# Spreading keys and queries in one set of transfers, and loading weights on the other queue

## The chip, the cores and the metric

The kernel runs on the eight cores of one Trainium2 chip. Each core works on 8 of the 64 batch items and the cores exchange nothing. The metric is the device time in microseconds of the slowest core, of one launch. Five engines work side by side on a core: TensorE (PE), VectorE (DVE), ScalarE (ACT), GpSimd (POOL) and SyncE (SP). Each runs its own list of instructions in order and waits on semaphores. SyncE and ScalarE also issue the DMA transfers, each on a queue of its own.

## What is computed

One layer of cross-attention with 16 heads of 8 columns, and a mixture of 16 experts with a shared one, on tokens of 128 columns:

```python
def _L0_xattn_ref(q, kv, w_q, b_q, w_kv, b_kv, w_out, b_out):   # 16 heads of 8
    qp = (q @ w_q + b_q).reshape(B, Nq, H, D).transpose(0, 2, 1, 3)
    kvp = (kv @ w_kv + b_kv).reshape(B, Nkv, 2, H, D).transpose(2, 0, 3, 1, 4)
    attn = jnp.einsum('bhqd,bhkd->bhqk', qp, kvp[0]) * SCALE
    attn = jax.nn.softmax(attn, axis=-1)
    out = jnp.einsum('bhqk,bhkd->bhqd', attn, kvp[1])
    return out.transpose(0, 2, 1, 3).reshape(B, Nq, C) @ w_out + b_out

def _L0_ffn_ref(x, gate_w, ws_in, vs_in, ws_out, e_win, e_vin, e_wout):   # 16 experts, 4 chosen
    g = jax.nn.sigmoid(xf @ gate_w.T)
    topv, topi = jax.lax.top_k(g, K)
    combine = jnp.zeros_like(g).at[jnp.arange(T)[:, None], topi].add(topv / jnp.sum(topv, axis=-1, keepdims=True))
    h = silu(jnp.einsum('td,edh->eth', xf, e_win)) * jnp.einsum('td,edh->eth', xf, e_vin) * combine.T[:, :, None]
    return silu(xf @ ws_in) * (xf @ vs_in) @ ws_out + jnp.einsum('eth,ehd->td', h, e_wout)

x = x + _L0_xattn_ref(_layernorm(x), ctx_1024, ...)      # x: 64 x 128 x 128, ctx_1024: 64 x 77 x 128
x = x + _L0_ffn_ref(_layernorm(x), ...)
```

## The kernel before

Everything of a core's 8 items is kept on the chip. The work has two parts that overlap: attention, item by item, and the experts, in two groups of four items (512 tokens) with nine tiles of 128 hidden columns each, 18 pieces in all. The order of the instructions of each engine is written out by hand in five lists (PE_ORDER, ACT_ORDER, DVE_ORDER, SP_ORDER, POOL_ORDER); a word such as `score:4` calls the stage `score` with the number 4. Whatever stands behind a waiting stage in its list waits too.

One item n goes through attention like this. SyncE loads x and ctx (`load`, four pieces by LOADS). VectorE takes the statistics (`stats1`, `mean1`), GpSimd turns them into factors (`scale1`, which takes items in the groups of RS1, items 4 to 7 at once in scale1:3), ScalarE normalises (`norm1`). TensorE transposes context and tokens (`turn`), ScalarE copies them (`turned`), TensorE multiplies by the key and query weights (`project`) and later the value weights (`project_v`). The keys and queries are kept as a rounded high part and a low rest: ScalarE writes the high part (`high`), VectorE the low part (`low_qk`), both into qk_part, which has two buffers.

Then SyncE spreads them over partitions, so that four heads lie in one quarter of the columns: `spread_k` makes three transfers (high, low, high) into kp, 32 partitions each, and `spread_q` three into qa (high, high, low). Both wait for the low part of the item (lo_ok); spread_k also waits for kp to be free of item n-2 (kp has two buffers, qa four). GpSimd (VectorE for item 0) makes masked copies of the keys (`keys`, into kz). TensorE computes four score quarters (`score`:4n to 4n+3, which wait for the masked keys and for the queries' transfers), VectorE takes maxima (`part_max`), TensorE and ScalarE put them into qa (`turn_max`, `maxima`), TensorE computes the shifted scores transposed (`shifted`:3n to 3n+2), ScalarE the exponentials (`expo`), TensorE the weighted values (`attend`). The rest is the division, the output projection (`turn_heads`, `normalise`, `turn_normal`, `project_out`), the residual and the second norm.

`warm:0` is a dummy matmul into an unused bank. It stands in PE_ORDER wherever the list's maker had TensorE wait, 33 times.

The expert weights are three blocks of 576 KB (win, vin, wout). ScalarE issues them in three transfers (`load_w`:0 to 2) behind turned:1, turned:2 and turned:2. The 320 KB matrix that picks an expert's gate for its hidden columns comes in a fourth (`load_w`:3); it lands in th and ScalarE rounds it into pick (`round_pick`). ScalarE and VectorE split the weights in a high and a low part (`split_high`, `split_low`).

The output bias goes through TensorE once (`bias_rows`, `output_bias`) and is added to x_s by GpSimd (`with_bias`). The waits that matter here:

```python
            def spread_q(n):                                   # SyncE
                sp.wait_ge(lo_ok, n + 1)
...
            def high(n):                                       # ScalarE
                if n >= 2:
                    act.wait_ge(k_in[n % 2], 48 * (n // 2))
                    act.wait_ge(q_in[n % 2], 48 * (n // 2))
...
            def score(i):                                      # TensorE
                if u == 0:
                    pe.wait_ge(kz_ok, n + 1)
                    pe.wait_ge(q_in[n % 2], 48 * (n // 2 + 1))
```

## Time and profile before

| | us |
|---|---|
| median of three runs | 124.13 (122.99 to 129.35) |
| profiled execution | 122.58 |
| its span on the slowest core (core 0) | 120.8 |
| spans of the eight cores | 112.6 to 120.8 |
| TensorE busy, core 0 | 106.2 (88%) |
| ScalarE busy | 77.1 (64%) |
| VectorE busy | 70.6 (58%) |
| GpSimd busy | 65.2 (54%) |
| DMA | 6.93 MB, 57 GB/s over the span |

The profile is of one execution. Its span runs from the first to the last instruction of a core; the profiled execution's own time is 1.8 us longer. "Granted clock" is the share of TensorE's full clock that it was given. The 40 slices are 3.02 us each. A row of a timeline has the start, the duration, the engine, the line in the kernel, the operation, what it writes and reads, how many of them, and in brackets the idle time of the engine ahead of it and what ended it.

### The profile page before, as it was taken

What the parts mean: (1) busy time and instruction counts of PE and PEld (TensorE: products, weight loads), DVE (VectorE), ACT (ScalarE), POOL (GpSimd) and SP (SyncE); (2) the same over time, 40 slices, a digit from 0 to 9 for tenths busy, and PEclk for the clock granted to TensorE, in tenths of its full rate; (3) what the DMA queues carried; (4) which work ended last, traced back from release to release, by engine and by line L of the source; (5) the groups of instructions that cost most, each with busy time, mean ns of one, the idle gap of its engine ahead of it and who ended that gap; (6) DMA issues with size and microseconds to landing.
All of it is one profiled execution on the core that took longest, in us unless ns stands there. A gap on an engine that the chain in (4) does not pass through costs nothing.

```text
span 120.8 us, 2439 instructions; the slowest of 8 cores (112.6 to 120.8 us)
## 1 busy us (share of the span) xinstructions
PE 106.2 (88%) x814; PEld 89.3 (74%) x814; DVE 70.6 (58%) x204; ACT 77.1 (64%) x184; POOL 65.2 (54%) x93
## 2 busy tenths in 40 slices
PE   3779999109999899999999999999998999999980
PEld 3559998109889888898887777788875888888850
DVE  4143745004419796784549979586559756778521
ACT  2431666105679999999968996658698625566520
POOL 8557298004850779477854043467447741958800
PEclk9999999955579999999999999999999999999998
DMA  3983739970311212211200000000000000002002
GB/s 90 195 229 103 211 77 221 260 133 18 90 24 29 80 34 80 71 46 49 60 5 0 0 5 0 3 0 3 0 5 0 0 0 0 0 0 87 0 0 87
DMA packets 14203, 6.93 MB, mean 57 GB/s; under 512 B 4128, under 2 KB 14112, under 8 KB 14192
## 3 DMA queue, kind: packets, MB, share of 16 engines
q1 hardware_dynamic: 10160, 4.21, 13.6%
q10 hardware_dynamic: 4032, 2.58, 8.8%
q8 instruction: 6, 0.10, 0.3%
q14 instruction: 5, 0.04, 0.1%
HBM read 3.63 MB, written 0.52 MB: 34 GB/s over the span
## 4 chain that ended last, share of the span: by engine, by line
PE 67%; ACT 12%; issue 10%; DMA 4%; DVE 3%; POOL 1%; SPq 1%; DVEq 0%; ACTq 0%; POOLq 0%
PE acc_ps L810 6%; PE back L907 6%; PE exp_ps L888 5%; DMA x_s<-in_x 4%; PE acc_ps L1005 3%; PE acc_ps L1007 3%; PE acc_ps L1006 3%; PE comb_ps L888 3%; ACT pT L556 3%; PE score_ps L863 2%; PE comb_ps L989 2%; PE front L837 2%; PE vin_ps L863 2%; PE front L846 2%; PE hin_ps L972 2%
## 5 line engine op out<-in xcount | busy, mean ns | idle before, releaser
L469 POOL TENSOR_TENSOR hid_lo<-hid,hid_hi 128x512 fp32r<-128x512 f32 x17 | 21.8, 1298 | 16.9 <-ACT hid_hi L604 16.9
L370 POOL TENSOR_TENSOR kz<-kp,ident_s 100x1024 fp32r<-100x1024 f32 (+1 forms) x14 | 16.9, 1229 | 15.1 <-DMA kp<-qk_part 15.0
L669 DVE TENSOR_REDUCE mx<-score_ps 128x4 f32<-128x312 f32 x20 | 9.5, 476 | 17.1 <-PE score_ps L864 16.9
L810 PE MATMUL acc_ps<-mx 128*128 128x128 f32 x66 | 14.1, 350 | 1.9 <-POOL mx L418 1.9
L604 ACT CAST hid_hi<-hid 128x512 fp32r<-128x512 f32 x18 | 10.8, 620 | 5.9 <-DVE hid L779 5.3
L810 PEld LDWEIGHTS acc_ps<-mx 128*128 128x128 f32 x66 | 12.1, 258 | 1.9 <-POOL mx L418 1.9
L863 PE MATMUL score_ps<-kz,qa 96*128 96x256 f32 x20 | 7.6, 381 | 5.9 <-issue 5.8
L556 ACT ACTIVATE pT<-exp_ps 128x512 f32<-128x512 f32 (+1 forms) x15 | 9.0, 598 | 3.3 <-PE exp_ps L888 3.2
L888 PE MATMUL exp_ps<-qa,kz 100*128 100x128 f32 (+1 forms) x60 | 9.2, 279 | 0.3
L907 PE MATMUL back<-pT,vz 128*32 128x128 f32 x256 | 9.4, 291 | 0.0
L863 PEld LDWEIGHTS score_ps<-kz,qa 96*128 96x128 f32 x20 | 4.0, 201 | 6.6 <-issue 6.4
L509 ACT ACTIVATE qk_part<-front,qkv_s 128x128 fp32r<-128x128 f32 (+1 forms) x13 | 3.9, 348 | 7.1 <-DMA qa<-qk_part 6.0
L888 PEld LDWEIGHTS exp_ps<-qa,kz 100*128 100x128 f32 (+1 forms) x60 | 7.6, 185 | 1.1 <-ACT pT L556 0.9
L907 PEld LDWEIGHTS back<-pT,vz 128*32 128x32 f32 x256 | 7.2, 117 | 1.6 <-issue 1.2
L779 DVE TENSOR_TENSOR hid<-hid,comb_ps 128x512 f32<-128x512 f32 x10 | 6.8, 678 | 1.1 <-PE comb_ps L989 0.9
L1005 PE MATMUL acc_ps<-hid_hi,wout_hi 128*128 128x512 f32 x18 | 7.3, 407 | 0.0
L774 DVE TENSOR_TENSOR hid<-ga,vin_ps 128x512 f32<-128x512 f32 x7 | 4.8, 685 | 4.0 <-PE vin_ps L974 1.8
L1007 PE MATMUL acc_ps<-hid_hi,wout_lo 128*128 128x512 f32 x18 | 7.1, 395 | 0.0
L1006 PE MATMUL acc_ps<-hid_lo,wout_hi 128*128 128x512 f32 x18 | 7.1, 395 | 0.0
L545 ACT CAST qa<-hin_ps 4x128 fp32r<-4x128 f32 x24 | 6.2, 257 | 0.5 <-PE hin_ps L872 0.2
L597 ACT ACTIVATE ga<-front 128x512 f32<-128x512 f32 x7 | 4.2, 602 | 3.5 <-PE front L974 3.5
L774 DVE TENSOR_TENSOR hid<-ga,back 128x512 f32<-128x512 f32 x7 | 4.8, 684 | 2.0 <-PE back L974 1.3
(192 smaller groups left out, 303.2 us busy)
## 6 DMA issues: line engine op xcount, KB each, us to landing
qa<-qk_part SPq DMA_DIRECT2D x24, 64.0 KB, 3.1
kp<-qk_part SPq DMA_DIRECT2D x24, 43.0 KB, 2.0
win_f<-in_win ACTq DMA_DIRECT2D x1, 576.0 KB, 4.7
vin_f<-in_vin ACTq DMA_DIRECT2D x1, 576.0 KB, 8.3
wout_f<-in_wout ACTq DMA_DIRECT2D x1, 576.0 KB, 11.0
th<-in_pick ACTq DMA_DIRECT2D x1, 320.0 KB, 9.3
...
```

Source lines behind the costliest of these rows:

```text
L370: last = eng.tensor_tensor(kz[:, n % 4, :, c0:c0 + QUART * w].rearrange("p u (l k) -> p u l k", l=QUART), kp[:, n % 2, :, k0:k0 + w].bitca ...
L469: pool.tensor_tensor(hid_lo[:, s, :], hid[:, s, :], hid_hi[:, s, :].bitcast(F32), ALU.subtract).then_inc(pool_lo_ok, 1)
L556: act.activation(pT[rows, n % 2, 4 * c:4 * c + 4, :], exp_bank(n, c)[rows, :].rearrange("p (t q) -> p t q", t=4), ACT.Exp, scale=SCALE).th ...
L604: nc.scalar.copy(hid_hi[:, s, :], hid[:, s, :]).then_inc(hid_hi_ok, 1)
L774: dve.tensor_tensor(hid[:, q % HBUF, :], ga[:, q % GBUF, :], vin_bank(q)[:, :], ALU.mult).then_inc(hv_ok, 1)
L810: pe.matmul(acc_ps[:, c:c + TOK], ident if n else zeros, ident if n else zeros, start=True, stop=True)
L863: pe.matmul(by_head[:, :, 0:MAIN], qa[0:PARTS, s, u, :], kz[0:PARTS, s, u, 0:KM], start=True, stop=True)
L888: last = pe.matmul(exp_bank(n, c)[0:w, 128 * t:128 * t + 128], kz[:, s, u, c0:c0 + w], qa[:, s, u, :], start=True, stop=True)
L907: last = pe.matmul(pv_ps[VC * g:VC * g + VC, TOK * half:TOK * half + TOK], vz[:, s4, PAIRS * tail + t, :], pT[:, s, 8 + t // 2 if tail els ...
L1005: pe.matmul(acc_ps[:, :], wout_hi[:, w], hid_hi[:, s, :], start=(p == 0), stop=False, skip_group_check=True)
L1006: pe.matmul(acc_ps[:, :], wout_hi[:, w], hid_lo[:, s, :], start=False, stop=False, skip_group_check=True)
L1007: pe.matmul(acc_ps[:, :], wout_lo[:, w], hid_hi[:, s, :], start=False, stop=(p == HT - 1), skip_group_check=True).then_inc(wout_mm, 1)
```

## The change

Keys and queries of an item lie side by side in one tile kq (kp and qa are views of it), with four buffers for both. qk_part has four parts of 128 columns (high keys, low keys, high queries, low queries), the keys padded from 86 to 128 columns with zeros that GpSimd writes once. An item from 1 on is spread in three transfers of 128 KB: `spread_high` (high keys with high queries) as soon as ScalarE's high part is there, and two in `spread_low` behind VectorE's low part. Item 0 keeps its six transfers. `keys` waits for all three. The expert weights and out_w are issued by SyncE, the expert weights in two pieces each (five and four tiles), between the spreads. The gate matrix isn't loaded: a mask of 16 columns (`chosen`) comes with the identity, and VectorE copies it out to 1024 columns (`round_pick`). x and ctx come in five pieces. All five lists are new; warm:0 stands 29 times.

```diff
+FIRST_PART = 5
-LOADS = ((0, 1), (1, 2), (2, 4), (4, 8))
+LOADS = ((0, 1), (1, 2), (2, 4), (4, 6), (6, 8))
...
 PE_ORDER = """
-warm:0 warm:0 warm:0 first_turn_k:0 warm:0 first_project_k:0 warm:0 warm:0 turn:0 output_bias:0 project:0 turn:1
-warm:0 warm:0 warm:0 warm:0 project:1 project_v:0 warm:0 warm:0 warm:0 warm:0 warm:0 project_v:1 warm:0 turn:2
-warm:0 warm:0 project:2 warm:0 warm:0 score:0 score:1 warm:0 warm:0 score:2 warm:0 project_v:2 score:3 warm:0 warm:0
-turn:3 warm:0 turn_max:0 warm:0 project:3 warm:0 warm:0 score:4 score:5 shifted:0 shifted:1 score:6 project_v:3
-score:7 shifted:2 warm:0 turn:4 turn_max:1 attend:0 project:4 score:8 turn_heads:0 shifted:3 shifted:4 score:9
+warm:0 warm:0 warm:0 warm:0 first_turn_k:0 warm:0 first_project_k:0 warm:0 turn:0 warm:0 project:0 turn:1 warm:0
+warm:0 warm:0 warm:0 project:1 project_v:0 warm:0 warm:0 warm:0 warm:0 warm:0 warm:0 project_v:1 warm:0 turn:2
+warm:0 warm:0 project:2 score:0 score:1 warm:0 warm:0 score:2 warm:0 project_v:2 score:3 warm:0 turn:3 turn_max:0
+warm:0 project:3 output_bias:0 warm:0 warm:0 shifted:0 shifted:1 score:4 project_v:3 score:5 shifted:2 score:6
+turn:4 score:7 warm:0 project:4 turn_max:1 attend:0 score:8 score:9 project_v:4 shifted:3 turn_heads:0 shifted:4
...
-score:22 score:23 turn_normal:3 shifted:12 shifted:13 project_out:3 warm:0 shifted:14 turn_max:5 score:24 warm:0
-warm:0 attend:4 score:25 shifted:15 shifted:16 score:26 turn_heads:4 shifted:17 turn_ffn:0 turn_ffn:1 turn_ffn:2
+score:22 shifted:12 turn_normal:3 shifted:13 score:23 shifted:14 project_out:3 score:24 turn_max:5 attend:4 score:25
+turn_ffn:0 turn_ffn:1 shifted:15 score:26 turn_ffn:2 turn_ffn:3 shifted:16 shifted:17 turn_heads:4 score:27 gate:0
...
 ACT_ORDER = """
...
+high:2 values:1 norm1:4 values:2 norm1:5 turned:3 maxima:0 high:3 norm1:6 expo:0 values:3 expo:1 turned:4 expo:2
+high:4 maxima:1 heads_out:0 values:4 norm1:7 expo:3 turned:5 heads_turned:0 expo:4 expo:5 high:5 maxima:2
+heads_out:1 split_high:0 expo:6 values:5 heads_turned:1 expo:7 expo:8 turned:6 maxima:3 heads_out:2 high:6 norm2:0
+expo:9 expo:10 heads_turned:2 expo:11 values:6 split_high:1 heads_out:3 turned:7 maxima:4 high:7 expo:12
...
 DVE_ORDER = """
-preset:0 stats1:0 mean1:0 stats1:1 mean1:1 bias_rows:0 first_low_k:0 stats1:2 mean1:2 stats1:3 stats1:4 mean1:3
-low_qk:0 stats1:5 output_bias:0 stats1:6 tail_values:0 low_qk:1 stats1:7 mean1:4 mean1:5 mean1:6 mean1:7 keys:0
+preset:0 stats1:0 mean1:0 stats1:1 mean1:1 stats1:2 stats1:3 first_low_k:0 round_pick:0 low_qk:0 mean1:2 mean1:3
+stats1:4 stats1:5 stats1:6 stats1:7 tail_values:0 low_qk:1 mean1:4 mean1:5 keys:0 mean1:6 tail_values:1 mean1:7
+part_max:0 low_qk:2 part_max:1 part_max:2 tail_values:2 part_max:3 bias_rows:0 output_bias:0 low_qk:3 part_max:4
...
 SP_ORDER = """
-load:0 load:1 load:2 load:3 spread_k:0 spread_q:0 spread_k:1 spread_q:1 spread_k:2 spread_q:2 spread_k:3 spread_q:3
-spread_k:4 spread_q:4 spread_k:5 spread_q:5 spread_k:6 spread_q:6 spread_k:7 spread_q:7
+load:0 load:1 load:2 load:3 load:4 spread_k:0 spread_q:0 spread_high:1 spread_low:1 load_o:0 spread_high:2
+spread_low:2 load_w:0 spread_high:3 spread_low:3 spread_high:4 load_w:1 spread_low:4 spread_high:5 spread_low:5
+load_w:2 load_w:3 spread_high:6 spread_low:6 spread_high:7 spread_low:7 load_w:4 load_w:5
...
 POOL_ORDER = """
-zero_values:0 zero_values:1 scale1:0 scale1:1 zero_values:2 zero_values:3 scale1:2 with_bias:0 sum_columns:0
-scale1:3 keys:1 with_bias:1 with_bias:2 keys:2 with_bias:3 with_bias:4 keys:3 keys:4 scale2:0 with_bias:5 keys:5
+scale1:0 scale1:1 zero_values:0 zero_values:1 zero_values:2 zero_values:3 scale1:2 scale1:3 keys:1 with_bias:0
+sum_columns:0 keys:2 with_bias:1 with_bias:2 keys:3 with_bias:3 with_bias:4 scale2:0 keys:4 keys:5 scale2:1 keys:6
...
-        qk_part = sb("qk_part", [128, 2, 2, QK], F32R)
-        qa = sb("qa", [AROWS, 4, QUART, TOK], F32R)
-        kp = sb("kp", [AROWS, 2, QUART, KX], F32R)
+        qk_part = sb("qk_part", [128, 2, 4, TOK], F32R)
+        kq = sb("kq", [AROWS, 4, QUART, 2, TOK], F32R)
+        kp, qa = kq[:, :, :, 0, :], kq[:, :, :, 1, :]
...
+            def to_rows(n, i, parts):
+                sp.dma_start(kq[QD * i:QD * i + QD, n % 4].bitcast(F32), qk_part[:, n % 2, parts, :].bitcast(F32)).then_inc(kq_in[n % 2], 16)
+            def spread_high(n):
+                sp.wait_ge(qk_ok, n + 1)
...
+                if n >= 4:
+                    sp.wait_ge(expin_mm, 3 * (n - 3))
+                to_rows(n, 0, slice(0, 3, 2))
+            def spread_low(n):
+                sp.wait_ge(lo_ok, n + 1)
...
+                to_rows(n, 1, slice(1, 3))
+                to_rows(n, 2, slice(0, 4, 3))
+            def load_w(i):
+                dst, src, done = ((win_f, win_d, win_in), (vin_f, vin_d, vin_in), (wout_f, wout_d, wout_in))[i // 2]
+                part = (slice(0, FIRST_PART), slice(FIRST_PART, HT))[i % 2]
+                sp.dma_start(by_tile(dst)[:, part], src[part].rearrange("t p c -> p t c")).then_inc(done, 16)
+            def load_o(n):
+                sp.dma_start(out_w_s[:, :], out_w_d).then_inc(o_in, 16)
...
             def keys(n):                                       # GpSimd
-                pool.wait_ge(k_in[n % 2], 48 * (n // 2 + 1))
+                pool.wait_ge(kq_in[n % 2], landed(n))
...
+            pool.memset(qk_part[:, :, 0:2, KX:].bitcast(F32), 0.0).then_inc(parts_padded, 1)
...
+            def round_pick(n):                                 # VectorE
+                dve.wait_ge(ident_in, 16)
+                dve.tensor_copy(pick[:, :].rearrange("p (e j) -> p e j", e=EXPERTS), chosen[0:COMB, :].unsqueeze(2).to_broadcast([COMB, EXPERTS, HID])
+                                ).then_inc(pick_set, 1)
```

`high` waits for the three transfers of item n-2 (for n = 2, for item 0's six), as before; `landed(n)` is 48 for each item of that parity so far.

## Rows read from the trace of the kernel before

**Rows 1.** The page's 40 slices: granted clock and DMA.

```profile
PEclk9999999955579999999999999999999999999998
DMA  3983739970311212211200000000000000002002
```

**Rows 2.** View of cores: span and mean granted clock.

```profile
core 0: 120.8 us, clock 0.954
...
core 7: 113.0 us, clock 0.997
```

**Rows 3.** Timeline of TensorE, core 0 (start, us, line, operation, idle before).

```profile
12.44 2.08 PE L810 MATMUL acc_ps<-mx 128*128 128x128 f32 x10
...
27.46 0.55 PE L863 MATMUL score_ps<-kz,qa 96*128 96x256 f32 x1 [5.81 <-issue]
...
39.33 0.33 PE L820 MATMUL front<-ident_s,ctx_s 128*128 128x128 f32 x1
```

**Rows 4.** The same timeline, core 7.

```profile
10.91 1.28 PE L810 MATMUL acc_ps<-mx 128*128 128x128 f32 x10
...
20.84 0.36 PE L863 MATMUL score_ps<-kz,qa 96*128 96x256 f32 x1 [0.67 <-POOL kz L370]
...
26.98 0.38 PE L863 MATMUL score_ps<-kz,qa 96*128 96x256 f32 x1 [0.87 <-POOL kz L370]
...
31.06 0.33 PE L820 MATMUL front<-ident_s,ctx_s 128*128 128x128 f32 x1
```

**Rows 5.** Windows, core 0: busy PE, PEld, DVE, ACT, POOL; PEclk, DMA share, GB/s.

```profile
22.00:24.00 2.00, 0.00 (x0) 0.00 (x0) 0.00 (x0) 0.00 (x0) 0.00 (x0) 1.00 1.13 269
24.00:26.00 2.00, 0.00 (x0) 0.00 (x0) 0.00 (x0) 0.00 (x0) 0.00 (x0) 0.59 1.00 148
```

**Rows 6.** Timeline of ScalarE, core 0: high:3 and round_pick.

```profile
27.48 0.59 ACT L509 ACTIVATE qk_part<-front,qkv_s 128x86 fp32r<-128x86 f32 x2 [5.95 <-DMA qa<-qk_part]
...
49.55 1.05 ACT L561 CAST pick<-th 80x1024 fp32r<-80x1024 f32 x1
```

**Rows 7.** Timeline of SyncE's issues, core 0.

```profile
4.09 1.64 SPq L384 DMA_DIRECT2D ctx_s<-in_ctx  x1
7.33 1.97 SPq L396 DMA_DIRECT2D kp<-qk_part  x3
...
15.45 4.36 SPq L404 DMA_DIRECT2D qa<-qk_part  x3
```

**Rows 8.** DMA issues of 15 to 20 us, core 0 (KB each, median us to landing).

```profile
th<-in_pick ACTq DMA_DIRECT2D x1, 320.0 KB, 9.3
qa<-qk_part SPq DMA_DIRECT2D x3, 64.0 KB, 7.4
```

**Rows 9.** DMA issues of 28 to 33 us, core 0.

```profile
qa<-qk_part SPq DMA_DIRECT2D x3, 64.0 KB, 2.4
kp<-qk_part SPq DMA_DIRECT2D x3, 43.0 KB, 2.0
```

**Rows 10.** Windows, core 0, within the attention stage (columns as in rows 5).

```profile
50.00:60.00 10.00, 9.84 (x118) 8.88 (x118) 6.23 (x20) 9.57 (x27) 7.50 (x12) 1.00 0.22 60
```

**Rows 11.** Timeline of VectorE, core 0: tail_values:0, low_qk:1, keys:0.

```profile
12.78 0.28 DVE L681 TENSOR_TENSOR vz<-front,ident_s 56x128 f32<-56x128 f32 x1 [2.64 <-PE front L846]
12.99 0.55 DVE L660 SCALAR_TENSOR_TENSOR qk_part<-comb_ps,qkv_s,qk_part 128x86 fp32r<-128x86 f32 x2
...
13.97 1.53 DVE L370 TENSOR_TENSOR kz<-kp,ident_s 100x1024 fp32r<-100x1024 f32 x2
```

**Rows 12.** Timeline of GpSimd, core 0: scale1:3 begins, keys:1.

```profile
14.20 1.09 POOL L451 TENSOR_SCALAR ve<-mv 128x4 f32<-128x4 f32 x1 [2.43 <-DVE mv L655]
...
17.44 2.42 POOL L370 TENSOR_TENSOR kz<-kp,ident_s 100x1024 fp32r<-100x1024 f32 x2
```

**Rows 13.** The page's DMA issues, whole span.

```profile
qa<-qk_part SPq DMA_DIRECT2D x24, 64.0 KB, 3.1
...
win_f<-in_win ACTq DMA_DIRECT2D x1, 576.0 KB, 4.7
```

More of the change, by code:

```diff
@@ L99 @@
-warm:0 attend:4 score:25 shifted:15 shifted:16 score:26 turn_heads:4 shifted:17 turn_ffn:0 turn_ffn:1 turn_ffn:2
-score:27 turn_ffn:3 turn_normal:4 attend:5 turn_max:6 gate:0 turn_heads:5 project_out:4 score:28 shifted:18
-project_v:7 turn_normal:5 score:29 shifted:19 score:30 project_out:5 shifted:20 score:31 hidden:0 turn_max:7
-attend:6 hidden:1 shifted:21 turn_ffn:4 turn_heads:6 turn_comb:0 shifted:22 hidden:2 shifted:23 down:0 turn_normal:6
-weights:1 attend:7 weights:2 hidden:3 weights:3 turn_heads:7 project_out:6 down:1 turn_ffn:5 turn_normal:7 hidden:4
@@ new lines @@
+warm:0 warm:0 warm:0 project:1 project_v:0 warm:0 warm:0 warm:0 warm:0 warm:0 warm:0 project_v:1 warm:0 turn:2
+warm:0 warm:0 project:2 score:0 score:1 warm:0 warm:0 score:2 warm:0 project_v:2 score:3 warm:0 turn:3 turn_max:0
+warm:0 project:3 output_bias:0 warm:0 warm:0 shifted:0 shifted:1 score:4 project_v:3 score:5 shifted:2 score:6
+turn:4 score:7 warm:0 project:4 turn_max:1 attend:0 score:8 score:9 project_v:4 shifted:3 turn_heads:0 shifted:4
+turn:5 score:10 turn_normal:0 score:11 shifted:5 project_out:0 project:5 turn_max:2 attend:1 project_v:5 score:12
@@ new lines @@
+score:13 turn_heads:1 shifted:6 shifted:7 turn_normal:1 score:14 score:15 shifted:8 project_out:1 turn:6 warm:0
+turn_max:3 attend:2 project:6 score:16 turn_heads:2 shifted:9 shifted:10 score:17 turn_normal:2 shifted:11
+project_v:6 score:18 project_out:2 score:19 attend:3 turn:7 turn_max:4 score:20 score:21 project:7 turn_heads:3
+score:22 shifted:12 turn_normal:3 shifted:13 score:23 shifted:14 project_out:3 score:24 turn_max:5 attend:4 score:25
+turn_ffn:0 turn_ffn:1 shifted:15 score:26 turn_ffn:2 turn_ffn:3 shifted:16 shifted:17 turn_heads:4 score:27 gate:0
@@ new lines @@
+turn_max:6 turn_normal:4 attend:5 score:28 shifted:18 project_out:4 turn_heads:5 score:29 shifted:19 turn_normal:5
+project_v:7 score:30 project_out:5 shifted:20 score:31 hidden:0 turn_max:7 attend:6 hidden:1 shifted:21 turn_ffn:4
+turn_heads:6 turn_comb:0 shifted:22 hidden:2 shifted:23 turn_normal:6 down:0 weights:1 attend:7 weights:2 hidden:3
+turn_heads:7 turn_ffn:5 project_out:6 down:1 weights:3 turn_normal:7 hidden:4 project_out:7 down:2 hidden:5 hidden:6
+weights:4 weights:5 turn_ffn:6 turn_ffn:7 hidden:7 gate:1 weights:6 hidden:8 hidden:9 weights:7 down:3 down:4
@@ new lines, in load_w @@
+            def load_w(i):
[4 more added lines that the diff above has]
+                sp.dma_start(out_w_s[:, :], out_w_d).then_inc(o_in, 16)
+            run(SP_ORDER, (spread_k, spread_q, spread_high, spread_low, load, load_o, load_w))
@@ L504, in high @@
                 act.wait_ge(qk_mm, n + 1)
-                if n >= 2:
-                    act.wait_ge(k_in[n % 2], 48 * (n // 2))
-                    act.wait_ge(q_in[n % 2], 48 * (n // 2))
-                for c, bias in ((slice(0, KX), bk_s), (slice(KX, QK), bq_s))[0 if n else 1:]:
-                    last = act.activation(qk_part[:, n % 2, 0, c], qk_ps(n)[:, c], ACT.Identity, bias=bias)
+                if n == 2:
+                    act.wait_ge(k_in0, 48)
+                    act.wait_ge(q_in0, 48)
+                elif n > 2:
+                    act.wait_ge(kq_in[n % 2], landed(n - 2))
+                for part, c, bias in ((0, slice(0, KX), bk_s), (2, slice(KX, QK), bq_s))[0 if n else 1:]:
+                    last = act.activation(qk_part[:, n % 2, part, 0:c.stop - c.start], qk_ps(n)[:, c], ACT.Identity, bias=bias)
                 last.then_inc(qk_ok, 1)
@@ L789, in residual2 @@
                 dve.tensor_tensor(out_s[:, g, c], unit_bank(j)[:, c], group_of(x2, g)[:, c], ALU.add).then_inc(out_ok, 1)
-            run(DVE_ORDER, (preset, keys, bias_rows, output_bias, first_low_k, split_low, stats1, mean1, low_qk, tail_values, part_max, one_over, normalise,
+            run(DVE_ORDER, (preset, round_pick, keys, bias_rows, output_bias, first_low_k, split_low, stats1, mean1, low_qk, tail_values, part_max, one_over, normalise,
                             residual1, stats2, mean2, gate_den, gate_value, gate_top, gate_best, gate_rest, gate_keep, gate_comb,
```

143 lines of the change are left out of this document (59 added, 84 removed).

## Prediction, made before the changed kernel ran

> **What bounds the kernel now.** I read the slices of the page first: the DMA row shows 9, 9, 7 in the seventh to ninth slice, and PEclk stands at 5 from the ninth to the eleventh, so a stretch of traffic is followed by a stretch of slow clock [rows 1]. The view of cores comes next: the same program ends after 113.0 us on core 7 and after 120.8 on core 0 [rows 2]. Eight microseconds between equal cores are no work; they are a wait whose length varies. The timeline of TensorE finds it. On core 0 score:4 starts at 27.46 after 5.81 us of idleness; on core 7 the same wait is 0.67 us [rows 3, 4]. The windows show what goes on meanwhile: from 22 to 26 us no engine works at all, the DMA engines are full, and the granted clock goes from 1.00 to 0.59 and then to the level of 1.2 GHz [rows 1, 5].
>
> What is awaited is told by ScalarE: high:3 starts at 27.48, after 5.95 us on a DMA into qa [rows 6]. score:4 and high:3 share the semaphore q_in[1], the queries of item 1. SyncE issued them from 15.45 on and needed 4.36 us for three issues [rows 7]. Issues between 15 and 20 us took 7.4 us (median) to land, with weights and the gate matrix of ScalarE's queue under way [rows 8]; the same 64 KB issued at 28 to 33 us took 2.4 [rows 9]. So 1.7 MB of weights and 320 KB of gate matrix hold up 192 KB on the other queue. Behind that, two engines share the attention stage: from 50 to 60 us ScalarE is busy for 9.57 of 10 us and TensorE for 9.84 [rows 10].
>
> **The change part by part**, on core 0, from its span of 120.8.
>
> 1. Weights off the early stretch. Ahead of item 2's spread only item 1's and 136 KB of out_w are on the queue. I take the wait ahead of score:4 as gone: -5.8. That needs the keys of item 1 as well. VectorE's keys:0 (1.53 us) now stands ahead of mean1:7, on which scale1:3 waits, and keys:1 is behind scale1:3 on GpSimd. low_qk:1 ends at 13.54; keys:0, two small ones, tail_values:1 (0.28) and mean1:7 bring it to 15.8 [rows 11]. scale1:3 lay between 14.20 and 17.44, so 3.2 us, to 19.0, and keys:1 takes 2.42, to 21.4 [rows 12]. TensorE was through with its work at 21.65 (27.46 - 5.81); in the new order two warms less (-0.5), but output_bias, shifted:0 and shifted:1 stand ahead of score:4, ten matmuls of 128 columns, and ten such took 1.28 us [rows 4]: 22.4. Keys:1 is ready a microsecond earlier; if that cover is gone, each microsecond costs one. keys:2 follows behind with_bias:0 and sum_columns at 21.4 + 0.8 + 2.4 = 24.6, and TensorE has the four scores of item 1, a turn and a projection ahead of score:8.
> 2. The slow clock. From score:4 to turn:5 core 0 takes 39.33 - 27.46 = 11.87 us; core 7, with a clock of 1.00, 31.06 - 20.84 = 10.22 [rows 3, 4]. With no idle stretch there is no fall: -1.65. Of core 7's 10.22, 0.87 is its own wait for keys:2, whose transfer was late there too: -0.9.
> 3. Fills. warm:0 stands 29 times, not 33. Ten records of it take 1.28 us once the clock is up, and a warm is two records: 0.26 each [rows 4]. Between 0 (a fill in a wait costs nothing) and -1.1; I take the whole, as three of the four filled the time ahead of attend:4, for which the new order has other work: -1.1.
> 4. round_pick leaves ScalarE: 1.05 us of a stage in which it is busy for 96% [rows 6, 10]. Between 0 and -1.05, as TensorE is as full; half: -0.5. On VectorE a copy of 80 x 1024 comes behind first_low_k:0, before 8 us. No row shows it; the nearest are 1.53 us for keys:0's 1248 columns and 0.28 for 128 [rows 11], so 1.2. VectorE idles for 2.64 us ahead of 12.78 [rows 11]: 0; without that cover up to 1.2, on item 0's low part.
> 5. Three transfers instead of six. SyncE issues 27 spreads, not 48, and 7 weight pieces: at 0.65 an issue (1.97 for three [rows 7]) 9 us of its queue freed. It waits for low parts in most items, so 0. The latency: before, the keys land 2.0 (three issues) + 2.0 behind the low part and the queries 3.9 + 2.4; after, all three must have landed, 1.3 for two issues + the landing of 128 KB. The trace has no such transfer: 2.0 (43 KB) below, 4.8 (twice the 64 KB) above; the slope between 43 and 64 KB gives 3.6, and as the high one is issued ahead of the low parts I take 3 [rows 9]. So 4.3, where the keys had 4.0; kz comes 0.3 later. Items are spread one ahead: 0. SyncE's new order has nothing else behind a low part's wait but later items and weights.
> 6. Loads in five pieces: two more issues, 1.0 us, on a queue idle from 5.73 to 7.33 [rows 7]: 0, at worst 0.3. The weights come later. win's second piece is issued behind high:4 and wanted some 6 us of ScalarE work later by split_high:0; vin's two are issued behind low_qk:5, some 9 us ahead of split_high:1. A whole 576 KB took 4.7 us from issue [rows 13]: covered, 0; if not, ScalarE waits for the rest and all behind it.
> 7. Which core ends last. The fills behind project_v:0 start at 10.91 on core 7 and at 12.44 on core 0, where ten records take 2.08 us instead of 1.28: the first matmuls run at half rate for longer on one core than on another [rows 3, 4]. The change doesn't touch that, and the worst of eight may be later than core 0: +0.5, between 0 and 1.
>
> Sum: 120.8 - 5.8 - 1.65 - 0.9 - 1.1 - 0.5 + 0.5 = 111.35 us of span. The profiled execution took 122.6 for 120.8 of span, 1.8 around it: **113.1 us**. That is 9.5 below that execution, and 0.911 of the median of the three runs, 124.13, which lies 1.5 above the execution.
>
> **Rivals.** *SyncE's ring is in the way* (0.16). Weights and spreads now share a queue. At 250 GB/s (269 in the fullest window [rows 5]) the 320 KB ahead of item 3 take 1.3 us, the 256 KB between the high and low part of item 4 take 1.0, the 576 KB ahead of item 6 take 2.3; if TensorE waits for each, 111.35 + 4.6 + 1.8 = 117.7. For it: weights delayed spreads even from the other queue [rows 8]. Against: the engines have other items' work for 1 to 2 us. The Trainium skill, "DMA: Bandwidth & Descriptors", section "Queues, rings and completion order", has a DMA engine alternate between rings of different queues and take one ring's descriptors in order. By this rule the old spreads got turns beside the weights and the new ones get none until the piece ahead is through, which speaks against this move; the sum by it is this rival's. The late landings on a queue that carried no weights agree with its first half.
>
> *Missing fills* (0.06). With four warms less, a short wait could become a fall of the clock. A fall cost 1.65 us (point 2); two give 116.4. Against: core 7 waits 0.67 and 0.87 us and then runs score matmuls as fast as before [rows 4]. The Trainium skill, "TensorE: Matmul & The Clock Gate", section "HAM oscillation — how this bites in real kernels", describes waits for DMAs that drop the clock again and again; core 0's fall agrees, none of core 7's waits does.
>
> *The stall stays* (0.10). The bytes remain but for 320 KB, all eight cores still load them in the attention stage, and a stall like score:4's stands at a later item: only fills are saved, 120.8 - 1.1 + 1.8 = 121.5. For it: the DMA slices of 9, 9 and 7. Against: from the tenth slice on they are at 0 to 3, there is room [rows 1].
>
> *Slower* (0.06). One mechanism: keys:n now waits for three 128 KB transfers, and they land so late that the keys of items 2 to 7 are each awaited. It decides from 2.0 us an item on: six times that is 12 us, as much as lies between 113.1 and 125. With a landing of 6.2 (twice the page's median of 3.1 for qa [rows 13]) in place of my 3, 3.2 x 6 = 19.2 us: 132.4. Against: that median holds the congested ones; the quiet ones take 2.4.
>
> **The numbers.** The forecast has 0.62. Its own range is 111.1 (the rest of point 4, 0.5; no lateness in point 7, 0.5; the lower landing once, 1.0) to 116.5 (worthless fills, 1.1; point 4 at nothing, 0.5; the upper landing once, 1.8). Eight in ten need the ring rival and the fills too, and something beyond for terms that I hold at zero: 110.5 to 118.5. A difference of 2% is about what a measurement of this kernel can tell from no change. Faster by more: 0.62 + 0.16 + 0.06, and 0.03 of the stall that stays, whose time is near the border: 0.87. Within 2%: the other 0.07. Slower: 0.06.
>
> **What would show it.** Right: no idle stretch of TensorE over 1.5 us between 10 and 60 us; no 5 in PEclk behind the start; spans of the cores within 3 us of each other; keys:1 ending near 21.4 and keys:2 near 24.6; ScalarE's high parts waiting for no DMA; no round_pick on ScalarE. Point 1 is wrong if score:4 still waits, then for GpSimd; point 5 if GpSimd's keys wait for transfers of quiet stretches; point 6 if the splits of the weights wait; the ring rival is right if waits stand at items 3, 4 and 6.

## The result, and the profile after

The changed kernel takes **113.03 us** (median of 4 executions, 112.58 to 115.35) where the kernel before, beside it, took 123.56 (122.43 to 129.35): a ratio of **0.914, 95% interval 0.902 to 0.925**. The forecast was 113.1. The execution that was profiled is the one of 115.35 us, in which one core's clock fell; the ratio leaves it out, and I read it on the cores that kept their clock.

Page of the changed kernel, busy time of its slowest core (core 6) and two rows of its 40 slices:

```profile
PE 105.6 (93%) x806; PEld 88.1 (78%) x806; DVE 74.1 (65%) x205; ACT 76.1 (67%) x183; POOL 64.7 (57%) x94
...
PEclk9996799999999999985558999999999999999996
DMA  2773478637247332930000000000000000000033
```

The DMA row has no 9, 9, 7 ahead of score:4 any more [rows 1]; the traffic lies spread over slices 2 to 18 (a slice is 2.84 us here). New are the 6 7 in slices 4 and 5 and the 8 5 5 5 8 from slice 18 on; the second stretch begins right behind the last weight pieces, slice 17 of the DMA row has a 9. The view of cores shows a clock under 0.99 on core 6 alone:

```profile
core 0: 110.4 us, clock 1.000
...
core 6: 113.5 us, clock 0.932
core 7: 110.2 us, clock 1.000
```

Core 0 went from 120.8 us to 110.4, core 7 from 113.0 to 110.2 [rows 2]. In the other three executions the slowest core ended at 111.1, 111.3 and 110.8. TensorE's timeline on core 0 at the place of the old stall (start, duration, what it is; a wait of note would stand in square brackets):

```profile
19.83 0.49 PE L824 MATMUL back<-out_w_s,bv_rep 128*128 128x128 f32 x2
20.16 0.61 PE L834 MATMUL acc_ps<-mx 128*128 128x128 f32 x4
20.52 0.64 PE L913 MATMUL exp_ps<-kq,kz 100*128 100x128 f32 x4
21.00 0.61 PE L913 MATMUL comb_ps<-kq,kz 100*128 100x128 f32 x4
21.45 0.34 PE L888 MATMUL score_ps<-kz,kq 96*128 96x256 f32 x1
```

score:4 starts at 21.45, with nothing waited for; before it was 27.46, after 5.81 us [rows 3]. GpSimd's timeline on the same core has the keys of items 1 to 3, and they are ready ahead of that:

```profile
17.80 2.41 POOL L374 TENSOR_TENSOR kz<-kq,ident_s 100x1024 fp32r<-100x1024 f32 x2
...
21.44 2.42 POOL L374 TENSOR_TENSOR kz<-kq,ident_s 100x1024 fp32r<-100x1024 f32 x2
...
25.72 2.42 POOL L374 TENSOR_TENSOR kz<-kq,ident_s 100x1024 fp32r<-100x1024 f32 x2 [1.04 <-DMA kq<-qk_part]
```

SyncE's timeline on core 0 shows what an item's transfers now cost its queue, 1.96 us for three issues (six, in groups of three, cost twice 1.97 or more [rows 7]):

```profile
12.67 1.96 SPq L403 DMA_DIRECT2D kq<-qk_part  x3
14.68 0.60 SPq L430 DMA_DIRECT2D out_w_s<-in_out_w  x1
```

### The profile page after: what moved, and what is told of

The parts are those of the page before. It is cut to its first block, busy times and chain, and to the rows that moved or that the text cites. A ratio compares the mean times of both kernels' runs of the same rounds, so it can differ in the third digit from the quotient of the medians.

```text
span 113.5 us, 2406 instructions; the slowest of 8 cores (108.5 to 113.5 us)
## 1 busy us (share of the span) xinstructions
PE 105.6 (93%) x806; PEld 88.1 (78%) x806; DVE 74.1 (65%) x205; ACT 76.1 (67%) x183; POOL 64.7 (57%) x94
## 3 DMA queue, kind: packets, MB, share of 16 engines
q1 hardware_dynamic: 12656, 6.57, 24.4%
## 4 chain that ended last, share of the span: by engine, by line
PE 75%; ACT 12%; issue 4%; DMA 4%; DVE 1%; POOL 1%; SPq 1%; DVEq 0%; ACTq 0%; POOLq 0%
PE acc_ps L834 5%; PE back L932 5%; PE exp_ps L913 4%; PE acc_ps L1030 4%; PE acc_ps L1032 4%; PE acc_ps L1031 4%; DMA x_s<-in_x 4%; PE score_ps L888 3%; PE comb_ps L1014 2%; PE hin_ps L997 2%; PE front L861 2%; PE hin_ps L955 2%; PE vin_ps L997 2%; PE comb_ps L913 2%; PE hin_ps L998 2%
## 5 line engine op out<-in xcount | busy, mean ns | idle before, releaser
L374 POOL TENSOR_TENSOR kz<-kq,ident_s 100x1024 fp32r<-100x1024 f32 (+1 forms) x14 | 18.0, 1306 | 4.6 <-DMA kq<-qk_part 4.5
L834 PE MATMUL acc_ps<-mx 128*128 128x128 f32 x58 | 11.9, 340 | 1.9 <-POOL mx L444 1.9
L834 PEld LDWEIGHTS acc_ps<-mx 128*128 128x128 f32 x58 | 10.1, 247 | 1.9 <-POOL mx L444 1.9
L487 POOL TENSOR_SCALAR ve<-mv 128x1 f32<-128x1 f32 x8 | 1.8, 228 | 14.6 <-DVE mv L732 14.3
L913 PE MATMUL exp_ps<-kq,kz 100*128 100x128 f32 (+1 forms) x60 | 9.7, 290 | 0.0
L913 PEld LDWEIGHTS exp_ps<-kq,kz 100*128 100x128 f32 (+1 forms) x60 | 8.2, 196 | 0.4
L888 PE MATMUL score_ps<-kz,kq 96*128 96x256 f32 x20 | 8.1, 405 | 0.0
L568 ACT CAST kq<-hin_ps 4x128 fp32r<-4x128 f32 x24 | 6.1, 256 | 0.5
L684 DVE SCALAR_TENSOR_TENSOR qk_part<-front,qkv_s,qk_part 128x128 fp32r<-128x128 f32 (+1 forms) x13 | 3.7, 327 | 3.3 <-ACT qk_part L532 3.3
L803 DVE TENSOR_TENSOR hid<-hid,exp_ps 128x512 f32<-128x512 f32 x6 | 4.1, 684 | 2.7 <-PE exp_ps L1014 2.7
```

The source lines that it names most:

```text
L374: last = eng.tensor_tensor(kz[:, n % 4, :, c0:c0 + QUART * w].rearrange("p u (l k) -> p u l k", l=QUART), kp[:, n % 4, :, k0:k0 + w].bitca ...
L803: dve.tensor_tensor(hid[:, q % HBUF, :], hid[:, q % HBUF, :], comb_bank(q)[:, :], ALU.mult).then_inc(dve_hid_ok, 1)
L834: pe.matmul(acc_ps[:, c:c + TOK], ident if n else zeros, ident if n else zeros, start=True, stop=True)
L888: pe.matmul(by_head[:, :, 0:MAIN], qa[0:PARTS, s, u, :], kz[0:PARTS, s, u, 0:KM], start=True, stop=True)
L913: last = pe.matmul(exp_bank(n, c)[0:w, 128 * t:128 * t + 128], kz[:, s, u, c0:c0 + w], qa[:, s, u, :], start=True, stop=True)
```

## The experiments

All stand beside runs of the kernel before of their own chip job: 122.49 us for the first four, 122.85 for the next four, 122.66 for the last four. Two columns need a word. "Held" is the median span of those cores, over all executions of the kernel, whose mean granted clock was 0.998 or more; "below" is the share of cores under 0.98. The ratio is left blank where the executions give no interval.

| kernel | median, us (lowest to highest, runs) | ratio to before | held, us | below |
|---|---|---|---|---|
| before (the 27 executions beside) | 122.5 to 122.9 | 1 | 113.2 | 0.75 |
| changed kernel | 113.03 (112.58 to 115.35, 4) | 0.914 [0.902, 0.925] | 110.1 | 0.06 |
| r1_late_weights | 124.08 (122.78 to 126.86, 10) | 1.008 [1.000, 1.015] | 115.0 | 0.74 |
| r2_early_weights | 119.09 (118.50 to 119.48, 4) | 0.965 [0.954, 0.975] | 112.9 | 0.50 |
| r3_six_transfers | 121.39 (119.03 to 124.31, 4) | | 110.9 | 0.72 |
| r4_no_late_fills | 118.99 (117.86 to 119.19, 5) | | none | 1.00 |
| r5_six_fills | 123.35 (119.56 to 124.63, 6) | | 112.3 | 0.75 |
| r6_late_fills | 119.38 (119.19 to 119.69, 4) | 0.977 [0.967, 0.986] | 116.3 | 0.00 |
| r7_before_fills | 121.73 (118.98 to 122.52, 4) | | 115.8 | 0.06 |
| r8_more_fills | 112.95 (112.46 to 113.31, 4) | 0.923 [0.913, 0.933] | 110.6 | 0.00 |
| r9_six_act_queue | 118.76 (116.11 to 122.23, 5) | | 111.7 | 0.33 |
| r10_pieces_act_queue | 116.21 (114.17 to 118.50, 5) | 0.939 [0.918, 0.959] | 110.6 | 0.15 |
| r11_pick_on_scalar | 112.99 (112.81 to 113.10, 4) | 0.922 [0.915, 0.929] | 110.7 | 0.00 |
| r12_whole_weights | 115.58 (113.38 to 118.13, 4) | | 109.9 | 0.16 |

### The weights' timing, in the old lists and in the new

r1: the kernel before, with the weights issued later by ScalarE, whole.

```diff
 ACT_ORDER (before)
-turned:1 load_w:0 ... turned:2 load_w:1 load_w:2 high:2 ... values:2 load_w:3
+high:2 load_w:0 ... high:4 load_w:3 ... high:5 load_w:1 ... high:7 load_w:2
 split_high:0 behind heads_out:1, split_high:1 behind values:6,
 split_low:0 behind residual1:1, split_low:1 behind part_max:25
```

> The kernel before with one thing of the change: the three weight transfers and the gate matrix are issued later by ScalarE (win behind high:2, gate matrix behind high:4, vin behind high:5, wout behind high:7), whole and on its own queue; their splits move behind them. Six transfers an item and all 33 fills stay. Theory (the weights ahead of item 1's and 2's spreads cost the stall and the slow clock, 5.8 + 1.65 + 0.9 us): span 112.5 to 114, a time of 114.5 to 116, ratio 0.93 to 0.94, with no idle stretch over 1.5 us ahead of score:4. Rival (the three wider transfers and the new lists give the gain): over 120.

Measured: 124.08 us, no gain. The stall shrank from 5.81 us to 1.62 on core 0. But later waits took its place. TensorE's timeline on core 0 (its rows with 0.7 us of wait or more, behind score:4):

```profile
36.31 0.45 PE L837 MATMUL front<-xcT,qkv_s 128*128 128x86 f32 x2 [0.96 <-ACT xcT L500]
...
46.59 0.49 PE L930 MATMUL hin_ps<-out_w_s,oT_s 128*128 128x128 f32 x2 [0.79 <-ACT oT_s L569]
...
57.77 0.39 PE L863 MATMUL score_ps<-kz,qa 96*128 96x256 f32 x1 [1.89 <-DVE mx L669]
```

and its windows show what follows them (columns: stretch, busy time of PE, PEld, DVE, ACT, POOL, granted clock, DMA share, GB/s):

```profile
50.00:60.00 10.00, 8.10 (x105) 6.79 (x107) 6.55 (x14) 7.42 (x19) 7.17 (x11) 0.90 0.33 94
60.00:70.00 10.00, 10.00 (x55) 9.21 (x48) 5.22 (x29) 4.75 (x12) 2.84 (x6) 0.50 0.00 0
```

Ten microseconds at a granted clock of 0.50, in which TensorE is busy without a gap and gets through 55 matmuls. Of this run's cores, the one that held its clock ended at 114.4 us and the ones at 0.91 to 0.94 at 121 to 124. So the theory that the weights' timing alone does it has fallen.

r2: the changed kernel, with the weights early and whole on ScalarE's queue, as before.

```diff
 SP_ORDER
-load_w:0 ... load_w:5
 ACT_ORDER
-turned:1 ... turned:2
+turned:1 load_w:0 ... turned:2 load_w:1 load_w:2
```

> The changed kernel with one thing undone: the weights are issued whole by ScalarE behind turned:1 and turned:2 as before, 1.7 MB (the gate matrix stays off). Theory: the stall returns, at score:4 or at item 2's keys, 4 to 6 us with a slow clock behind it on the slowest core, time 118 to 122. Rival (one queue or pieces matter little): under 115.

Measured: 119.09 us, 6.1 above the changed kernel, in the theory's range. The stall is back, now at item 2. TensorE's timeline on core 7, and its windows:

```profile
29.94 0.39 PE L887 MATMUL score_ps<-kz,kq 96*128 96x256 f32 x1 [3.82 <-POOL kz L374]
```

```profile
20.00:30.00 10.00, 6.08 (x74) 5.36 (x74) 3.40 (x10) 6.23 (x20) 3.48 (x6) 1.00 0.77 169
30.00:40.00 10.00, 10.00 (x85) 9.37 (x85) 5.28 (x17) 6.85 (x18) 5.74 (x10) 0.66 0.29 65
```

Item transfers issued between 16 and 22 us landed there after 7.6 us (median of four; the other cores have 4.5 to 6.8), with this weight transfer beside them; in the same stretch of the changed kernel the cores have 3.1 to 3.6 us. The row is from that stretch of core 7:

```profile
wout_f<-in_wout ACTq DMA_DIRECT2D x1, 576.0 KB, 10.7
kq<-qk_part SPq DMA_DIRECT2D x4, 128.0 KB, 7.6
```

r1 and r2 together: moving the weights is needed, and it pays only with lists in which nothing else waits. How much of the 6.1 us is the timing's isn't isolated, as r2 undoes the queue and the pieces too: r10 and r12 below, which undo one of these each, stand 3.2 and 2.5 us above the changed kernel by the medians (1.6 and 0.8 by the lowest). But neither has a long wait for the keys of item 2.

### What a wait costs beside itself: the clock

r4: the changed kernel with nine warms less.

```diff
 PE_ORDER, from score:0 on
-score:1 warm:0 warm:0 score:2 warm:0 project_v:2 ... (nine warm:0 in all)
+score:1 score:2 project_v:2 ...
```

> The changed kernel without the nine fills from score:0 on. Theory (point 3, 0.26 us a fill where TensorE is never idle): up to 2.3 us faster, 110.8 to 112.5. Rival (fills stand where TensorE waits anyway): 112.6 to 113.4 and idle stretches in their place. Second rival (missing fills let the clock fall): slower than 114 with a granted clock under 0.98.

Measured: 118.99 us. None of the 40 cores kept its clock, though no single wait of TensorE between 10 us and the falls is over 0.88 us (on core 4 they are 0.41, 0.41 and 0.35). Core 4, windows:

```profile
10.00:20.00 10.00, 8.73 (x52) 7.92 (x52) 5.97 (x19) 5.30 (x17) 5.74 (x12) 1.00 0.54 105
20.00:30.00 10.00, 9.65 (x72) 8.52 (x72) 3.93 (x11) 6.21 (x20) 7.28 (x11) 0.55 0.46 100
30.00:40.00 10.00, 10.00 (x81) 9.19 (x81) 5.00 (x17) 6.81 (x17) 2.44 (x5) 0.59 0.41 92
```

The second rival is right: matmuls on zeros that look like dead weight hold the clock, and without them the kernel loses 6 us. The share of busy time doesn't tell the two kernels apart: core 4 of the changed kernel is busy for 8.84 of the same ten microseconds and keeps its clock.

r6: r1 with 22 warms at its waits. The eight ahead of score:27 write over columns of acc_ps in which the transposed tokens of group 0 stand (turn_ffn), so the experts work on other values there; the instructions are the same in number and size.

```diff
 PE_ORDER (of r1)
+7 warm:0 ahead of score:4, 4 ahead of project:5, 3 ahead of project_out:2, 8 ahead of score:27
```

> The kernel before with its weights moved later as in r1_late_weights (124.08 us), and 22 warms put where that run's TensorE waited: seven ahead of score:4, four ahead of project:5, three ahead of project_out:2, eight ahead of score:27. In r1_late_weights the cores whose clock stayed at 1.00 ended at 114.2 to 115.0 us and those at 0.91 to 0.94 at 119 to 125. Theory (the clock's falls, set off by these waits, are what ate the gain): waits stay or are filled, the clock holds above 0.985 on nearly all cores, cores end at 114.3 to 116, median 116 to 118.5 us. Rival (the waits themselves and the later weights cost the time): 121 us or more.

Measured: 119.38 us, 4.7 less than r1, with more matmuls and no other change. The same stretch of core 0 as above:

```profile
50.00:60.00 10.00, 9.90 (x132) 8.95 (x132) 5.13 (x14) 7.24 (x21) 6.32 (x8) 1.00 0.18 48
60.00:70.00 10.00, 9.79 (x86) 7.87 (x86) 8.92 (x35) 8.63 (x19) 3.85 (x8) 1.00 0.01 2
```

86 matmuls in ten microseconds in place of 55. The clock theory holds; the time is 0.9 above its range because the fills are not free in these lists (held cores at 116.3, not 115.0). The rival had 121 or more. With the clock held in both, r6 is still 6.4 us above the changed kernel (held cores 116.3 and 110.1). 1.3 of that may be the 22 warms (r1's held cores are at 115.0); the rest, about 5 us, belongs to the new lists, the transfers and the queue together, and no run divides it.

r7: the kernel before with 16 warms more ahead of score:4.

> The kernel before with sixteen more warms ahead of score:4 (about 2.9 us at full clock), so that part of the stall there is spent in matmuls on zeros; nothing else is changed and the DMAs stay as they were. Prediction's price of the clock's dip (1.65 us once): 121 to 122.5 us, the stall still there and shorter by what the warms take. Rival (each fall costs 3 to 5 us; a core at a mean granted clock of 0.954 loses some 5 us of its 120): 117.5 to 120.5 us, the slowest cores at a clock above 0.98, while cores with hardly a stall end 2 to 3 us later than before, at 115 or 116.

Measured: 121.73 us (118.98 to 122.52). The median lies in the range of the prediction's price, but most cores did hold the clock (0.06 of them below 0.98, 0.75 before) and ended at 113.9 to 118.1, median 115.8, as the rival had it. So it doesn't decide the price of a fall. It gives one for the sixteen warms: 2.6 us on held cores (115.8 for 113.2), 0.16 each. But the stall's length varies from core to core, and where it is longer than the fills it stays. In the profiled execution core 5 ended last; TensorE's timeline and the row of cores:

```profile
27.53 0.36 PE L863 MATMUL score_ps<-kz,qa 96*128 96x256 f32 x1 [2.33 <-issue]
```

```profile
core 5: 120.6 us, clock 0.972
```

r8: the changed kernel with six warms more.

```diff
 PE_ORDER
+2 warm:0 ahead of output_bias:0, 2 ahead of shifted:12, 2 ahead of score:24
```

> The changed kernel with six more warms: two ahead of output_bias:0, two ahead of shifted:12, two ahead of score:24. Theory (a core that holds its clock ends at 110.3 us; the slowest executions of the changed kernel are those in which a core's clock falls at 50 us although TensorE shows no idle stretch): 112.8 to 113.8 us, about 1 us of it for the warms, all cores at a clock of 0.99 or more, and no execution above 114.5. Rival (the fall on core 6 had another cause than TensorE's load): the same 1 us dearer and still an execution in four or so at 115 or more.

Measured: 112.95 us (112.46 to 113.31), no core below 0.98. Six warms cost the median nothing and the held cores 0.5 us (110.6 for 110.1). That they prevented the fall near 50 us isn't shown: r11 has none of them and no fall in four executions either.

### Six transfers against three, and who issues the weights

r3: the changed kernel, six transfers an item.

```diff
-                to_rows(n, 0, slice(0, 3, 2))        # spread_high
-                to_rows(n, 1, slice(1, 3))           # spread_low
-                to_rows(n, 2, slice(0, 4, 3))
+                for i, part in enumerate((0, 1, 0)):  # all six in spread_low
+                    sp.dma_start(kp[...], qk_part[:, n % 2, part, 0:KX]).then_inc(kq_in[n % 2], 16)
+                for i, part in enumerate((2, 2, 3)):
+                    sp.dma_start(qa[...], qk_part[:, n % 2, part, :]).then_inc(qq_in[n % 2], 16)
```

> The changed kernel with six transfers an item from item 1 on, as before: three of 43 KB for the keys, three of 64 KB for the queries, all behind the low part, keys and queries awaited apart. Theory (point 5: the form of the spread is worth nothing, as items are spread one ahead): within 0.6 us of the changed kernel, 112.5 to 113.7. Rival (SyncE's issue time had been a limit): 1 to 3 us slower, with waits of keys or scores for transfers of items 4 to 6.

Measured: 121.39 us, 8.4 above the changed kernel (lowest against lowest: 119.03 and 112.58, 6.45). Neither expectation comes near. Cores that held their clock end at 110.9, close to the changed kernel's 110.1; the rest is lost on cores that didn't. The first wait behind 20 us stands at output_bias, which needs out_w_s. VectorE and TensorE on core 4:

```profile
20.26 0.23 DVE L649 COPY bv_rep<-out_w_s 128x128 f32<-128x128 f32 x1 [3.24 <-DMA out_w_s<-in_out_w]
```

```profile
20.54 0.80 PE L827 MATMUL back<-out_w_s,bv_rep 128*128 128x128 f32 x2 [1.81 <-DVE bv_rep L649]
```

r5: r3 with six warms ahead of output_bias:0.

> Six transfers an item as in r3_six_transfers (121.39 us), and six warms put ahead of output_bias:0 in TensorE's list. Theory (the six transfers do no harm of their own after item 1: they push the load of out_w_s back, output_bias:0 then waits 0.8 to 1.8 us, and TensorE's clock falls after it): the wait is spent in warms, the clock holds, and with the 1.2 us that six warms take where nothing is waited for the median is 112.5 to 115.5 us, most cores at a granted clock above 0.985. Rival (six transfers delay the keys themselves, whatever TensorE does in between): 118 us or more, with waits for kz or qa in the chain of every slow core.

Measured: 123.35 us (119.56 to 124.63), in the rival's range. My theory was wrong about the place: no core of the profiled execution (119.56 us) now falls at 20 us, but six of eight fall later, two at 46 us and four between 51 and 55. Cores 2 and 3 are the two. SyncE's timeline on core 3 shows the queue:

```profile
17.03 1.81 SPq L422 DMA_DIRECT2D kq<-qk_part  x3
18.88 2.74 SPq L424 DMA_DIRECT2D kq<-qk_part  x3
...
35.77 1.86 SPq L424 DMA_DIRECT2D kq<-qk_part  x3
37.68 1.14 SPq L429 DMA_DIRECT2D vin_f<-in_vin  x2
```

An item takes 3.7 to 6.4 us of issuing here. vin_f is issued at 37.68, and on core 3 of the changed kernel at 32.62, and the split of it waits on ScalarE, with the item's copy for TensorE behind it (ScalarE, then TensorE, core 3):

```profile
43.42 1.15 ACT L542 CAST vin_hi<-vin_f 128x1152 fp32r<-128x1152 f32 x1 [2.59 <-DMA vin_f<-in_vin]
...
44.86 0.38 ACT L523 COPY xcT<-front 128x256 f32<-128x256 f32 x1
```

```profile
45.29 0.45 PE L864 MATMUL front<-xcT,qkv_s 128*128 128x86 f32 x2 [2.73 <-ACT xcT L523]
```

That explains two falls, not six. Cores 4 and 5 waited 1.23 and 2.08 us at the same place and kept their clock. The other four (0, 1, 6 and 7) fell behind a wait at the last transposition of group 0 (turn_ffn:3), for ScalarE, which waits for GpSimd's factors of scale2:3. GpSimd, ScalarE and TensorE on core 0:

```profile
43.33 2.42 POOL L375 TENSOR_TENSOR kz<-kq,ident_s 100x1024 fp32r<-100x1024 f32 x2 [2.90 <-DMA kq<-qk_part]
...
48.15 1.44 POOL L493 TENSOR_SCALAR nm<-mv,rs 128x1 f32<-128x1 f32 x1
```

```profile
49.62 0.49 ACT L564 ACTIVATE xln<-x,nm,rs 128x128 f32<-128x128 f32 x1 [1.23 <-POOL nm L493]
```

```profile
50.17 0.33 PE L966 MATMUL acc_ps<-ident_s,xln 128*128 128x128 f32 x1 [1.28 <-ACT xln L564]
```

keys:6, ahead of scale2:3 in GpSimd's list, waited 2.90 us for its transfers (2.46 on core 0 of the changed kernel), and the last operation of scale2:3 took 1.44 us; on core 0 of the changed kernel it took 0.26. Why it did stays open. The same 1.44 us stands ahead of a fall on core 7 of r3 and core 6 of r9, and on no core of the changed kernel. So the transfers of the keys themselves, the rival's cause, may have a part in it.

r9 and r10 take the weights off SyncE again, at unchanged times: r9 with six transfers, r10 with three.

```diff
 SP_ORDER
-load_o:0 ... load_w:0 ... load_w:5
 ACT_ORDER
+load_o:0 behind norm1:2, load_w:0 behind turned:3, load_w:1 behind maxima:1,
+load_w:2 load_w:3 behind expo:6, load_w:4 load_w:5 behind norm2:1
```

> Six transfers an item as in r3_six_transfers (121.39 us), without the added warms, but out_w_s and the six pieces of the weights are issued by ScalarE at the times at which SyncE issues them in the changed kernel, so that SyncE's queue holds keys and queries alone. Theory (what hurt was SyncE's issue time: an item's six transfers take it 3.7 us against 1.95 us, and out_w_s, win_f and vin_f stand behind them and come 2 to 5 us later): no wait for out_w_s or vin_f any more, median 112.8 to 115 us. Rival (six smaller transfers delay kz or qa by themselves): 118 us or more, TensorE waiting for kz or qa.

> The changed kernel, three transfers an item, with out_w_s and the six pieces of the weights issued by ScalarE at the same times instead of by SyncE; about 0.4 us of ScalarE for each issue, 2.8 us over 30 us in which it is 90% busy. Theory (the queue that carries the pieces doesn't matter, only when they start): 112.8 to 114.5 us, the waits for kq on GpSimd as before at about 4.6 us. Rival of the prediction (pieces and keys in one queue delay each other by some 4 us): faster than the changed kernel, 110.5 to 112, GpSimd's waits for kq at 2 us or less.

Measured: r9 118.76 us (lowest 116.11), r10 116.21 (lowest 114.17). Both are above what the theories had, and r9 lies in its rival's range. Its waits for out_w_s and vin_f are gone, as the theory had it, but TensorE waits for kz on five of eight cores, 0.5 to 1.0 us, as the rival had it. The clock fell on three cores of its profiled execution (0, 3 and 6), each within about 2 us of a wait near 1 us: 0.99 and 1.01 us for kz, 1.28 us for the chain just shown. The two runs share a wait that ScalarE's issuing makes: the second piece of vin held it for 1.96 us on core 0 of r10 (ScalarE, then TensorE):

```profile
32.17 0.37 ACTq L504 DMA_DIRECT2D vin_f<-in_vin  x1
...
32.58 1.96 ACTq L504 DMA_DIRECT2D vin_f<-in_vin  x1
34.63 0.43 ACT L552 COPY vz<-front 64x64 f32<-64x64 f32 x2 [1.85 <-issue]
```

```profile
35.40 0.80 PE L955 MATMUL hin_ps<-out_w_s,oT_s 128*128 128x128 f32 x2 [1.91 <-ACT oT_s L588]
```

r10 stands 3.2 us over the changed kernel by the medians, 1.6 by the lowest, and all eight of its profiled cores have this wait, of 0.5 to 1.9 us. And the waits for kq on GpSimd did not shrink when no weights stood in their queue. The rows are of core 0, in all, times and longest, of the changed kernel and then of r10; over the eight cores the totals are 4.5 to 5.6 us and 5.9 to 7.9:

```profile
POOL kz L374 <- DMA kq<-qk_part: 4.6, 4, 2.5
```

```profile
POOL kz L374 <- DMA kq<-qk_part: 6.2, 4, 2.2
```

So a queue shared by pieces and keys is not what makes keys wait here, against the prediction's ring rival. (Beside it stood the rule of the Trainium skill, "DMA: Bandwidth & Descriptors", section "Queues, rings and completion order", that a ring's descriptors are taken in order. No run here shows that order; the consequence drawn from it, a longer wait for the keys, isn't seen at these sizes and times.) r9 less r10 is the price of six transfers with nothing else on their queue: 2.5 us by the medians, 1.9 by the lowest, with TensorE waiting up to 1.0 us for kz. The other 4.5 of r3's 6.45 us by the lowest I put down to what stands behind the six on SyncE's queue; it is a remainder of four runs' lowest times, and not shown alone.

### Two small parts alone

r11: round_pick on ScalarE behind heads_turned:2, still from the 16 columns on chip.

> The changed kernel with the gate matrix still spread on chip, but by ScalarE behind heads_turned:2, where the kernel before copied it, not by VectorE at 7.4 us. Prediction's step (0.5 us, range 0 to 1.05): 113.3 to 113.8 us. Rival (ScalarE's 1 us stands beside TensorE, which waits for nothing there): 112.8 to 113.3 us. Third (the 1 us makes TensorE wait and its clock fall in some executions): 114 us or more.

Measured: 112.99 us, 0.04 from the changed kernel: the second expectation. It takes ScalarE 1.06 us, and nothing is late by it that matters.

r12: each weight whole, at its first piece's time, on SyncE.

> The changed kernel with each weight in one transfer of 576 KB on SyncE, at the time of its first piece, not in pieces of 320 and 256 KB. Theory (at these times no item's transfers are awaited closely enough): 112.8 to 114.5 us. Rival (the pieces are needed: 576 KB ahead of an item's 384 KB in one queue delay its landing by 2 us, GpSimd's kz comes late, TensorE waits at score:8 and its clock falls): 116 us or more.

Measured: 115.58 us (113.38 to 118.13), between the theory's range and the rival's. The profiled execution, the one of 113.38, has no wait of TensorE of 0.4 us or more between 12 and 75 us, and its cores end like those of the changed kernel, though the clock of core 7 fell for some 3 us at 51; the other three each have a core or two at a clock of 0.92 to 0.95. With four executions each (one of four fell in the changed kernel) this is inconclusive: pieces may help the clock, and they save no time on cores that hold it.

## Why the prediction was right, and where not

- **Point 1, the stall (-5.8): right in size, incomplete in cause.** It is gone, and r2 brings 6.1 us and a stall back, with the weights early and whole on ScalarE's queue. But I put it down to the weights alone. r1 has their timing without the new lists and gains nothing; r6 shows why (4.7 us of fallen clock at waits that the old lists left open), and that some 5 us more hang on the rest of the change. Keys:1 ended at 20.2, forecast 21.4: scale1:3 took 2.4 us, not 3.2 (15.41 to 17.84). Keys:2 ended at 23.9, forecast 24.6. score:4 was reached at 21.45, forecast 22.4.
- **Point 2, no slow clock (-1.65, and -0.9 for the wait): right here, but the price came from one fall that began inside the stall.** By two-microsecond windows of core 0 before (0.59 from 24 to 26 us, 0.85 from 34 to 36) it lasted from 24.4 to 34.6 us, and up to 27.46 TensorE was idle anyway. Over the 40 cores of r10 the span is fitted by 110.5 + 103 x (1 - granted clock), over the 32 of r3 by 110.9 + 104 x (1 - clock), which puts a core at 0.955 4.6 us later. These fits hold the waits that set a fall off as well, and the price isn't fixed: core 6 of the changed kernel, at 0.932, ended 3.2 us behind the median of the others, where they would have 7. A part of its slow clock lay from 9 to 13 us, and that cost nothing visible: project:7 starts at 41.48 us on it and at 42.03 on core 0.
- **Point 3, fills (-1.1): wrong.** I priced them at 0.26 us each on the path. Six more (r8) cost the held cores 0.5 us, 0.08 each, and the median nothing; 22 (r6) cost 0.06 each, sixteen in one place (r7) 0.16. Nine fewer (r4) cost 6. At 0.08, four fewer in the change were worth some 0.3, an estimate.
- **Point 4, round_pick (-0.5): the bound at 0 was the right one.** r11 differs by 0.04 us. On VectorE of core 0 it took 0.68 us at 7.37, not 1.2, covered as said (two of the eight cores show 2.1 and 2.4).
- **Point 5, three transfers (0): the step that fails worst.** It holds for the latency (the page's median for 128 KB is 3.3 us, I took 3) but not for SyncE's time. I counted 9 us of its queue freed and wrote 0, as it "waits for low parts in most items". That was the queue of before. In the changed kernel out_w_s and the weights stand behind the spreads, and six transfers make them late, and some 2 us come from the six themselves (r9 less r10): 8.4 us in all (6.45 by the lowest). Most of it is clock, as cores that hold it lose 0.8. The first point's gain needs this one.
- **Point 6 (0): right.** No split waits for a weight in the changed kernel, and TensorE's waits at output_bias stay at 0.7 us or less.
- **Point 7 (+0.5, a slowest core at 111.35): right.** 111.1, 111.3 and 110.8 where no clock fell.
- **The sum.** That it came within 0.1 us is luck. Points 3 and 4 gave 1.6 us and were worth 0.3. What made up for it is on cores without a stall too: held cores went from 113.2 us to 110.1, 3.1 us, of which points 2's wait and 3 explain 1.2. With early weights in the new lists (r2) such cores are at 112.9, which hints that the weights cost these cores too; but they are only six, from 110.4 to 114.5, and r1's late weights in the old lists gave 115.0. How the gain divides over timing, transfers and lists was not tried and stays open.
- **The rivals.** Missing fills, at 0.06, named the strongest mechanism in the kernel; this change avoids it by its lists, and 116.4 would have been too low a price. The ring rival finds no support for keys (r10); its neighbour, issue time on SyncE, is real (r3, r5). The stall that stays and the slower case did not come; the landing of 128 KB, 3.3 us, is far from the 6.2 that the slower case needed.
- **The signs named ahead:** no wait of TensorE over 1.5 us, right (the longest of any core between 10 and 60 us is 0.66 us, on core 4); cores within 3 us of each other, right in three executions, 5.0 in the profiled one; no 5 in PEclk behind the start, wrong on core 6; no transfer awaited by ScalarE's high parts and no round_pick on ScalarE, right. The sign against point 5 did come: GpSimd's keys wait for transfers, 4.5 to 5.6 us in all on a core. TensorE waits for none of them, and before it was 15.0 us on core 0.
